# Weight products of batches 2 and 4 as one two-by-two block product with seven block products

**Profiler page.** One profiled execution on the slowest core, in us unless ns is written; L12 is line 12 of the kernel. 1 busy time (PEld: TensorE's weight loads), 2 busy tenths in 40 slices (PEclk: granted clock), 3 DMA queues, 4 the chain that ended last, 5 costly groups with the idle time before them and its releaser, 6 DMA issues.

```text
span 290.4 us, 3812 instructions
## 1 busy us (share of the span) xinstructions
PE 285.7 (98%) x1388; PEld 224.8 (77%) x1388; DVE 213.8 (74%) x327; ACT 161.0 (55%) x245; POOL 18.1 (6%) x35
## 2 busy tenths in 40 slices
PE   8999999999999999999999999999999999999995
PEld 8875666657688888888888888888888888888783
DVE  4979333146577899994699996766796999987982
ACT  4754141406365457883548775634685587753771
POOL 5000000000032203000202000010000000000000
PEclk9999999999999999999999999999999999999999
DMA  6997899987032411479611489401035133272005
GB/s 176 383 419 289 340 403 367 372 314 309 2 95 83 183 74 72 144 265 358 248 72 73 164 275 390 187 0 72 26 122 214 74 146 147 81 267 85 37 37 217
DMA packets 13409, 55.05 MB, mean 190 GB/s; under 512 B 1616, under 2 KB 1616, under 8 KB 11088
## 3 DMA queue, kind: packets, MB, share of 16 engines
q1 hardware_dynamic: 10800, 45.64, 42.2%
q10 hardware_dynamic: 2592, 9.18, 7.9%
HBM read 38.03 MB, written 16.78 MB: 189 GB/s over the span
## 4 chain that ended last, share of the span: by engine, by line
PE 97%; DVE 1%; issue 0%; ACT 0%; POOL 0%; ACTq 0%; POOLq 0%
PE tile L1305 33%; PE tile L1274 22%; PE tile L1123 12%; PE aux L1159 6%; PE acc L1091 5%; PE tile L1240 4%; PE tile L1106 3%; PE spare L1159 3%; PE acc L1159 3%; PE tile L1062 2%; PE aux L1145 1%; PE aux L1069 1%; PE aux L1213 1%; PE spare L1145 1%; PE acc L1145 1%; DVE rs L736 0%
## 5 line engine op out<-in xcount | busy, mean ns | idle before, releaser
L1305 PE MATMUL tile<-xs,qs 128*128 128x512 f32 x420 | 97.4, 390 | 0.0
L1305 PEld LDWEIGHTS tile<-xs,qs 128*128 128x128 f32 x420 | 78.7, 188 | 16.9 <-issue 0.6
L1274 PE MATMUL tile<-xs,qs 128*128 128x512 f32 x288 | 68.2, 390 | 0.0
L1274 PEld LDWEIGHTS tile<-xs,qs 128*128 128x128 f32 x288 | 54.1, 188 | 11.2
L839 DVE TENSOR_TENSOR xs<-stream,xs 128x1024 fp32r<-128x1024 f32 x33 | 39.9, 1221 | 10.3 <-ACT xs L437 10.0
L736 DVE TENSOR_TENSOR rs<-rtmp,rs 128x512 fp32r<-128x512 f32 x32 | 22.0, 688 | 25.7 <-ACT rs L381 25.2
L381 ACT CAST rs<-rtmp 128x512 fp32r<-128x512 f32 x32 | 19.7, 621 | 34.9 <-PE tile L1123 24.2
L437 ACT CAST xs<-stream 128x1024 fp32r<-128x1024 f32 x33 | 34.3, 1049 | 4.3 <-ACT stream L492 1.9
L1123 PE MATMUL tile<-rs,w0s 128*128 128x512 f32 x144 | 34.7, 396 | 0.1
L1123 PEld LDWEIGHTS tile<-rs,w0s 128*128 128x128 f32 x144 | 26.5, 188 | 10.0 <-issue 4.2
L507 ACT ACTIVATE stream<-tile,dts 128x512 f32<-128x512 f32 x40 | 26.6, 686 | 12.3 <-PE tile L1305 12.1
(11 more groups left out here) (143 smaller groups left out, 256.4 us busy)
## 6 DMA issues: line engine op xcount, KB each, us to landing
stream<-in_w2u SPq DMA_DIRECT2D x13, 1024.0 KB, 8.0
stream<-in_xT SPq DMA_DIRECT2D x21, 512.0 KB, 4.6
out<-stream ACTq DMA_DIRECT2D x17, 512.0 KB, 2.7
out<-stream SPq DMA_DIRECT2D x14, 512.0 KB, 2.9
xr<-in_xT SPq DMA_DIRECT2D x11, 512.0 KB, 4.3
xr<-in_w2u SPq DMA_DIRECT2D x3, 1024.0 KB, 6.5
w1s<-in_w1n SPq DMA_DIRECT2D x4, 256.0 KB, 5.2
base<-in_wm SPq DMA_DIRECT2D x1, 1024.0 KB, 8.4
```

The source lines that it names most:

```text
L1274: last = nc.tensor.matmul(tiles[o][:], q_slot(b, cc)[:, u, cols], x_slot(b, (h, cc // 2))[:, v, cc % 2], start=cc == 0 and (u, v) == (0, 0 ...
L1305: last = nc.tensor.matmul(tiles[bank + m][:], q_slot(b, q)[:, u, cols], x_slot(b, x)[:, v, k], start=opens and k == 0 and (u, v) == (0, 0) ...
```

**Old kernel.**

| | before |
|---|---|
| time, median of 3 runs | 291.79 us (291.7 to 291.96) |
| the profiled execution, its time | 292.16 us |
| its span | 290.4 us |
| PE busy | 285.7 us (98%), 1388 instructions |
| VectorE busy | 213.8 us (74%) |
| ScalarE busy | 161.0 us (55%) |
| granted TensorE clock | 0.998 |
| VectorE / ScalarE busy from 25 to 45 us | 10.04 / 5.34 us |
| VectorE / ScalarE busy from 45 to 60 us | 4.68 / 4.73 us |
| VectorE / ScalarE busy from 60 to 75 us | 8.11 / 5.16 us |

**Computes.**

```python
x_a, x_b = jnp.split(h @ w2 + b2, 2, axis=-1)      # h from cond_1024
layer = base_layer[None] + einsum('bdr,bkr->bdk', x_a, x_b)
x = x + (x + einsum('btc,bco->bto', x, layer))
ys = cond_1024 * 512 ** -0.5
d = rsqrt(einsum('bi,io->bo', ys * ys, weight * weight) + 1e-08)
out = x + einsum('bsi,io->bso', x * ys[:, None, :], weight) * d[:, None, :]
```

**Patch.** The weight products of batches 2 and 4 are made together. W0 is taken in four quarters of 256x256; R_2 and R_4 stand side by side, so that a block of their quarters is 256 by 512. With Strassen's scheme the product takes seven block products of 12 matmuls each, 84 in all, in place of 96. The four sums of W0's quarters (s1 to s4) are made and split once for both; the sums of R's quarters (t1 to t4) are made for both batches by operations of 256 columns for each, or of 1024. The results in PSUM are copied out by ScalarE (after steps 0, 2, 4 and 5) or added to what was copied by VectorE (after steps 1, 3 and 6). The batches' weight products come in the order 1, 3, the pair, 0. Some small tensors move to other places, and two loads wait for other semaphores.

```diff
-ORDER = (1, 2, 3, 4, 0, 5, 6, 7)
+ORDER = (1, 3, 0, 5, 6, 7)
+NO = {b: i for i, b in enumerate(ORDER)}
+FIRST = 3
+PAIR = (2, 4)
+PAIR_SLOT = {"b11": 0, "b21": 1, "t2": 2, "t3": 3, "t1": 4, "b22": 0, "t4": 1}
+PAIR_T = ("b11", "b21", "t2", "t1", "t3", "b22", "t4")
+PAIR_S = ("s1", "s3", "s2", "s4")
 LATE_STEP = {6: 1, 7: 3}
-W2_AFTER = {(1, 0): 3, (1, 2): 3, (2, 0): 3, (2, 2): 3, (3, 0): 4}
+W2_AFTER = {(1, 0): 3, (1, 2): 3, ("pair", 0): 3, ("pair", 2): 3, ("pair", 4): 4}
...
+        s1_raw = base[:, 3, 1].rearrange("p (k n) -> p k n", k=2)
+        pair_raw = {"b11": rtmp[:], "t1": rtmp[:], "t3": rtmp[:], "b22": base[:, 4, 0:2], "b21": base[:, 4, 2:4],
+                    "t2": base[:, 4, 2:4], "t4": base[:, 4, 2:4]}
+        def pair_t(x):
+            at = PAIR_SLOT[x]
+            return xs[:, at] if at < X_RING else qs[:, 6:8]
+        def w0_quarter(i, j):
+            return w0raw[:, 2 * j:2 * j + 2, 2 * P * i:2 * P * i + 2 * P]
+        s_raw = {"s1": s1_raw, "s3": w0_quarter(1, 0), "s2": w0_quarter(0, 0), "s4": w0_quarter(0, 1)}
+        def w1_part(i, j, k):
+            return w1s[:, 2 * i + k, 2 * P * j:2 * P * j + 2 * P]
+        def pair_block(o, j):
+            return base[:, PAIR[0] - 1:PAIR[1]:PAIR[1] - PAIR[0], o, 2 * P * j:2 * P * j + 2 * P]
...
+            sp.wait_ge(mask_ready, 1)
             sp.dma_start(b2s, b2q).then_inc(b2_loaded, 16)
-            sp.wait_ge(w0_lo, KC)
+            sp.wait_ge(t_lo, len(PAIR_T))
             sp.dma_start(w0nat, w0n).then_inc(w0n_loaded, 16)
...
-            for b in (1, 2):
-                for kc in range(KC - 1):
-                    r_high(b + 1, kc)
-                evacuate_base(b)
-                r_high(b + 1, KC - 1)
-            for kc in range(KC - 1):
-                r_high(4, kc)
+            def pair_scale(x, i, j):
+                for k in range(2):
+                    for g, batch in enumerate(PAIR):
+                        nc.scalar.activation(pair_raw[x][:, k, 2 * P * g:2 * P * g + 2 * P], w1_part(i, j, k), ACT.Copy,
+                                             scale=ys[:, batch, 2 * i + k:2 * i + k + 1]).then_inc(t_scaled, 1)
+            def t_high(x):
+                nc.scalar.copy(pair_t(x)[:, 0], pair_raw[x]).then_inc(t_hi, 1)
+            def pair_evacuate(name, j, oh, h):
+                for m in range(2):
+                    act.wait_ge(pair_done, 2 * j + m + 1)
+                    nc.scalar.copy(pair_block(2 * oh + m, h),
+                                   tiles[m][:].rearrange("p (g n) -> p g n", g=2)).then_inc(pair_copied, 1)
+            act.wait_ge(r_lo, 2 * KC)
+            pair_scale("b11", 0, 0)
+            for i, s in enumerate(PAIR_S):
+                act.wait_ge(s_stepped, i + 1)
+                nc.scalar.copy(qs[:, i, 0].rearrange("p (k n) -> p k n", k=2), s_raw[s]).then_inc(s_hi, 1)
+            act.wait_ge(t_eyed, 4)
+            t_high("b11")
+            act.wait_ge(s_lo, 4)
+            pair_scale("b21", 1, 0)
+            act.wait_ge(t_scaled, 8)
+            t_high("b21")
+            pair_scale("b22", 1, 1)
+            evacuate_base(1)
+            act.wait_ge(t_stepped, 5)
+            t_high("t2")
+            t_high("t1")
+            act.wait_ge(t_stepped, 9)
+            t_high("t3")
+            act.wait_ge(t_eyed, 8)
+            act.wait_ge(pair_done, 2)
+            t_high("b22")
+            pair_evacuate("a", 0, 0, 0)
+            act.wait_ge(t_stepped, 13)
+            act.wait_ge(pair_done, 4)
+            t_high("t4")
+            r_high(2, 0)
+            r_high(2, 1)
+            pair_evacuate("b", 2, 1, 0)
+            r_high(2, 2)
+            r_high(2, 3)
+            pair_evacuate("c", 4, 1, 1)
...
-            evacuate_base(3)
-            r_high(4, 3)
+            pair_evacuate("c12", 5, 0, 1)
...
+            def t_low(x):
+                dve.wait_ge(t_hi, PAIR_T.index(x) + 1)
+                nc.vector.tensor_tensor(pair_t(x)[:, 1], pair_raw[x], pair_t(x)[:, 0].bitcast(F32),
+                                        ALU.subtract).then_inc(t_lo, 1)
+            def pair_eyes(x, i):
+                for k in range(2):
+                    for g, batch in enumerate(PAIR):
+                        blk = pair_raw[x][:, k, 2 * P * g + P * k:2 * P * g + P * k + P]
+                        nc.vector.scalar_tensor_tensor(blk, ident[:], dinv[:, batch, 2 * i + k:2 * i + k + 1], blk,
+                                                       ALU.mult, ALU.add).then_inc(t_eyed, 1)
+            def pair_less(x, i, j, what):
+                for k in range(2):
+                    for g, batch in enumerate(PAIR):
+                        cols = slice(2 * P * g, 2 * P * g + 2 * P)
+                        nc.vector.scalar_tensor_tensor(pair_raw[x][:, k, cols], w1_part(i, j, k),
+                                                       ys[:, batch, 2 * i + k:2 * i + k + 1], pair_raw[what][:, k, cols],
+                                                       ALU.mult, ALU.subtract).then_inc(t_stepped, 1)
+            def pair_add(name, j, copied, oh, h):
+                for m in range(2):
+                    dve.wait_ge(pair_done, 2 * j + m + 1)
+                    dve.wait_ge(pair_copied, copied + m + 1)
+                    to = pair_block(2 * oh + m, h)
+                    nc.vector.tensor_tensor(to, tiles[2 + m][:].rearrange("p (g n) -> p g n", g=2), to,
+                                            ALU.add).then_inc(pair_added, 1)
+            nc.vector.tensor_tensor(s1_raw, w0_quarter(1, 0), w0_quarter(1, 1), ALU.add).then_inc(s_stepped, 1)
+            nc.vector.tensor_tensor(w0_quarter(1, 0), w0_quarter(1, 0), w0_quarter(0, 0),
+                                    ALU.subtract).then_inc(s_stepped, 1)
+            dve.wait_ge(s_stepped, 1)
+            nc.vector.tensor_tensor(w0_quarter(0, 0), s1_raw, w0_quarter(0, 0), ALU.subtract).then_inc(s_stepped, 1)
+            dve.wait_ge(s_stepped, 3)
+            nc.vector.tensor_tensor(w0_quarter(0, 1), w0_quarter(0, 1), w0_quarter(0, 0),
+                                    ALU.subtract).then_inc(s_stepped, 1)
+            dve.wait_ge(t_scaled, 4)
+            pair_eyes("b11", 0)
+            for i, s in enumerate(PAIR_S):
+                dve.wait_ge(s_hi, i + 1)
+                to, hi = [qs[:, i, v].rearrange("p (k n) -> p k n", k=2) for v in (1, 0)]
+                nc.vector.tensor_tensor(to, s_raw[s], hi.bitcast(F32), ALU.subtract).then_inc(s_lo, 1)
+            t_low("b11")
+            dve.wait_ge(t_lo, 1)
+            pair_less("t1", 0, 1, "b11")
+            t_low("b21")
+            dve.wait_ge(t_scaled, 12)
+            pair_eyes("b22", 1)
+            dve.wait_ge(t_stepped, 4)
+            dve.wait_ge(t_eyed, 8)
+            dve.wait_ge(t_lo, 2)
+            nc.vector.tensor_tensor(pair_raw["t2"], pair_raw["b22"], pair_raw["t1"],
+                                    ALU.subtract).then_inc(t_stepped, 1)
+            t_low("t2")
+            t_low("t1")
+            dve.wait_ge(t_lo, 4)
+            pair_less("t3", 0, 1, "b22")
+            pair_less("t4", 1, 0, "t2")
+            t_low("t3")
+            t_low("b22")
+            pair_add("c11", 1, 0, 0, 0)
+            t_low("t4")
+            dve.wait_ge(t_lo, len(PAIR_T))
             r_build(2)
-            r_build(3)
-            r_scale(4, 0)
-            r_scale(4, 1)
-            r_low(4, 0)
-            r_scale(4, 2)
-            r_low(4, 1)
-            r_scale(4, 3)
+            pair_add("c22", 3, 4, 1, 1)
...
+            pair_add("c21", 6, 2, 1, 0)
...
+            def pair_left(q, u, k, m):
+                if q[0] == "s":
+                    return qs[:, PAIR_S.index(q), u, 2 * P * k + P * m:2 * P * k + P * m + P]
+                i, j = int(q[1]) - 1, int(q[2]) - 1
+                return w0s[:, u, 2 * j + k, 2 * P * i + P * m:2 * P * i + P * m + P]
+            def pair_product(between):
+                copied = {2: 0, 4: 2, 5: 4}
+                added = {3: 0, 6: 2}
+                for j, (q, x, bank, opens) in enumerate(STEPS):
+                    pe.wait_ge(t_lo, PAIR_T.index(x) + 1)
+                    if q[0] == "s":
+                        pe.wait_ge(s_lo, PAIR_S.index(q) + 1)
+                    for m in range(2):
+                        if j < 2:
+                            pe.wait_ge(bank_free, KC + bank + m + 1)
+                        elif bank == 0:
+                            pe.wait_ge(pair_copied, copied[j] + m + 1)
+                        else:
+                            pe.wait_ge(pair_added, added[j] + m + 1)
+                        for k in range(2):
+                            for u, v in ((0, 0), (0, 1), (1, 0)):
+                                last = nc.tensor.matmul(tiles[bank + m][:], pair_left(q, u, k, m), pair_t(x)[:, v, k],
+                                                        start=opens and k == 0 and (u, v) == (0, 0),
```

(91 more changed lines are left out.)

**Outcome.** New time over old: 0.9909, so faster.

The changed kernel takes 289.49 us (median of 6 runs, 289.05 to 290.34), the one before 292.07 us in the same comparison (6 runs, 291.7 to 292.67). The ratio is 0.9909, 95% interval 0.9891 to 0.9927: 2.6 us, or 0.9%, faster. The profiled execution's span went from 290.4 to 288.1 us.

The account below looks back on a forecast made before the run. TensorE was taken to bound the stretch of weight products: 2.7 us from 12 fewer matmuls and up to 1.0 from pace, 3.5 gross, minus 0.8 of waiting, gives 2.7 us faster, 289.1 us, range 287.8 to 290.9.

Parts of the forecast that it names:

- two terms of its sum: The gross gain on TensorE, estimated at 3.5 us, and the wait for a PSUM bank, taken as 0.8 us.
- TensorE sets the end here: In the stretch of weight products TensorE's groups follow without a gap; nothing later seems to wait for a clock time.
- the w2 loads arrive as before: The w2 units keep their places between groups of twelve matmuls, so their loads were forecast to arrive unchanged.
- The gross gain of 3.5 us: TensorE's weight products: 22.7 us become 19.0 at most, 2.7 from 12 fewer matmuls, up to 1.0 from pace.
- the pace term: New block products, six matmuls in a row into one bank, start every 0.227 us, not 0.237: up to 1.0 us gained.
- The loss of 0.5 to 1 us at step 2: TensorE waits for the first result's copy, queued on ScalarE behind roundings after batch 3's product; 0.8 us was subtracted.
- its own two clock times: First result's bank copied out by ScalarE at about 48 us; TensorE wants that bank at about 47.5 us.
- later steps wait little: Later block products of the pair have w2 units between them, so they should wait little; no size given.
- The way to the other side: Costlier handovers, later copies holding TensorE at steps 3, 4 and 6 too: four 1.2 us waits, 293.1 us; slower 0.07.

**Why the prediction was right.**

It forecast 289.1 us in a range of 287.8 to 290.9, and 289.49 was measured. The main mechanism is right; two terms of its sum were too large and nearly cancelled. The main cause of the outcome is the count of matmuls on the engine that bounds this stretch. The kernel before with 12 of its weight matmuls simply left out took 289.47 us, and the changed kernel with its 12 saved matmuls given back took 292.37 us, beside 292.13 for the kernel before. In the traces the stretch of weight products (from the 12 matmuls ahead of those that the change replaces to the transposes behind them) took 34.42 us before, 31.70 us with 12 matmuls left out, and 31.92 us with the change: 2.72 and 2.50 us less.

- That TensorE sets the end here and nothing later waits for a clock time: right. From the transposes to the end it is 219.5 us both before and after, and VectorE's 13.4 and ScalarE's 9.3 us of additional work cost 0.22 us together.
- That the w2 loads arrive as before: right. The first three w2 units between the products take 2.71 us before and 2.72 after.
- The gross gain of 3.5 us, 2.7 from the count and up to 1.0 from a faster pace: the count is right, the pace term failed. The prediction read 0.237 us from 24 old matmuls and 0.227 us from 12 that fill one bank in a row, and put the difference down to how many matmuls in a row go into one bank. The old ones have the steady pace of 0.227 us too: 24 behind w2 work took 5.68 us, 36 behind w2 work 8.39, so 12 more cost 2.71. What 24 matmuls take beyond that (0.23 us) comes with the two changes of work at the ends of a group: behind w2 work the second matmul starts 0.335 us after the first, the ten distances behind that are 224 to 237 ns, and the first w2 matmul starts 0.32 us after the last one of the product. The starts in the trace of the kernel before show it (ns from each of the 24 matmuls at 36.46 us to the next one, the last value to the first w2 matmul):

```
335 228 230 234 236 224 230 237 228 232 231 227 227 227 226 227 227 226 228 226 226 227 227 319
```

  The pair has as many such changes as the two products had. With its 12 matmuls given back it gained nothing: the stretch took 34.64 us against 34.42.
- The loss of 0.5 to 1 us at step 2 (the pair's third block product, which needs a bank that ScalarE copies out behind the operands t3 and b22): the cause is right, the size failed. The sum took 0.8 us, though its own two clock times, 48 us for the copy and 47.5 for TensorE, are 0.5 apart. It is 0.22 us, 0.10 of waiting and 0.12 of wider distances between the matmuls behind it, and it vanished when the copy was put ahead of t3 and b22 on ScalarE. Counted from the start of batch 3's last 12 matmuls, the copy was forecast to be done after 11.5 us and was after 11.2; TensorE was forecast to want it after 11.0 us and did after 11.3, because 12 matmuls, w2 work and 12 more take 2.81, 2.72 and 2.87 us, 8.4 together and not 8.1. The misreading of the pace at changes of work thus enlarged the gain and, in part, the wait. Both terms were too large, by 0.8 and by 0.6 us, and that their difference came out close (2.7 forecast, 2.6 measured) is in good part luck.
- That later steps wait little: right. The block products behind it (steps 3 to 6) take 2.81 to 2.87 us each, as 12 matmuls without a wait do beside w2 work.
- The way to the other side, later copies holding TensorE at four places: it didn't happen. But the margin is thin. With ScalarE's first copy put behind 2 us of further casts the kernel took 293.47 us, slower than before the change. In its profiled execution the stretch took 3.5 us more than in the changed kernel: 1.9 of waiting, and 1.6 with a lower granted clock.

**What to carry to other kernels.**

A saving in the number of matmuls is worth its count times the steady start-to-start distance where TensorE is the bound, not times the duration of one matmul (390 ns here) and not times an average that holds the changes of work at a group's ends. In this case the total of the work that the scheme put on the other engines mattered little (22.7 us more, 0.22 us lost); what mattered was which copy out of PSUM stood in an engine's program behind operands that weren't wanted yet. Put the copy that frees a bank ahead of it, and look at how much room there is, since a wait costs more than its length: 0.10 us of waiting cost 0.22 us here, and 1.9 us more of it cost 3.5 us more, the lower clock included.

**What was not expected of the hardware.**

- In the kernel whose ScalarE makes two more casts ahead of that copy, an idle time of 1.83 us in the midst of dense matmuls brought TensorE's granted clock down from 1.00 to 0.57 in the stretch from 52.00 to 54.49 us; for the same 12 matmuls in the changed kernel it is 1.00. Behind the idle time the first distances were 306, 234 and 255 ns, then seven of 426 to 427 ns and one of 407 followed. 427 is nearly twice 227: the lower level of the clock, 1.2 GHz. The granted clock was back at 1.00 in the w2 work behind them, and these 12 matmuls took 4.51 us, 1.6 us more than in the changed kernel. The Trainium skill, "TensorE: Matmul & The Clock Gate", section "Wait — 56ns, not 53.3ns?", gives 426.7 ns from start to start for 512 columns at 1.2 GHz, with which these matmuls agree. All six executions of that kernel took 293.33 to 294.75 us, with a mean granted clock of 0.992 to 0.994; where in the kernel it fell was seen in the one that was profiled.
- The Trainium skill, same section, gives 215.7 ns for 512 columns at 2.4 GHz. The steady distance in the traces here is 226 to 228 ns at a granted clock of 1.00, so here the measurement decides; what makes it 11 ns longer is open.
- A change between w2 work and weight products costs time in every one of these kernels: 12 matmuls that would take 2.72 us at the steady distance take 2.85 to 2.87 us behind w2 work and 2.81 ahead of it.
- A wait leaves a trace behind it as well. After 0.10 us of waiting for the copy the next distances were 306 ns and then 225 to 235, in place of 226 to 227, which cost 0.12 us more than the wait itself.
